# Selective layer by transposed squares and one up-and-select product; two head-by-head attentions prepared in halves, without filler products between heads

### What is the reference?

```python
def L0_attn(x):                       # layer 0, "rope": 16 query heads, 4 key heads of 16, causal
    q = rope((x @ q_a_w @ q_b_w))     # ranks: 256 -> 32 -> 256
    kv = x @ kv_a_w @ kv_b_w          # 256 -> 128 -> 4 heads x (16 of k, 16 of v)
    return softmax(q @ rope(k).T * 16**-0.5, causal) @ v @ out_w + out_b

def L1_ffn(x):                        # layer 3, selective: N = 8 experts, rank 8
    x_diff = x[:, None] - select_mean_diff[None, :, None]
    x_diff = x_diff / norm(x_diff, axis=3)
    score = (einsum('nds,bntd->bnts', select_weight, x_diff) ** 2).sum(-1)
    gate = sigmoid(imp_slope * (score - imp_center))
    scale, idx = gate.max(1), gate.argmax(1)
    low = einsum('btdh,btd->bth', lora_update[idx], x - debias_w[idx])
    return (1 - scale) * x + scale * (bias_w[idx] + einsum('btdh,bth->btd', lora_degen[idx], low))

def L3_attn(x):                       # layer 6, "bias": 16 heads of 16, causal, after an rmsnorm
    q, k, v = (xn @ w.T + b for w, b in ((wq, bq), (wk, bk), (wv, bv)))
    return softmax(q @ k.T * 16**-0.5, causal) @ v @ wo.T + bo
```

### What was edited?

The load of the stream no longer waits for the constants, which the first boundary waits for instead, and its 14 products of zeros are 7. Layer 0 waits for its weights in three groups, copies the two low-rank results out one by one, and rotates, splits, turns and copies the queries in halves; heads 0 and 1 are scored before the second half is turned. Layer 6 splits and turns keys in two parts, takes its value product apart around the first two scores, and moves the copy of the values and the cut of the stream behind them. In both, the product of zeros between heads is gone, the output bias is written ahead of the output product, and the tail goes tile by tile. The selective layer forms the squares in the transposed layout from `xT` (five experts on ScalarE, three on VectorE), sums them by products with a column of ones, makes the select and the up product as one of 128 columns with the debias folded into its shift, and multiplies the chosen rank and the one-hot row into one array that one turn and one down product (bias rows appended) finish.

```diff
--- before.py
+++ after.py
...
+                sp.dma_start(dst[:], core.d[name]).then_inc(core.constants, 16)
+            sp.wait_ge(loaded, 16)
 
...
         @block.tensor
         def _(pe):
             pe.wait_ge(filled, 1)
-            core.keep_busy(pe, core.psum[:, 0:BANK], 14)
...
 
     nt = core.nt
...
                 sp.wait_ge(weight_in, 16)
...
                 for n in range(nt):
...
 
         @block.scalar
         def _(act):
...
-            loads = [(w_qa, "q_a_w", "(k p) r -> p k r"), (w_qb, "q_b_w", None), (w_kva, "kv_a_w", "(k p) r -> p k r"),
-                     (w_kvb, "kv_b_w", None), (table, "rope", None)]
+            loads = [(w_kva, "kv_a_w", "(k p) r -> p k r"), (w_qa, "q_a_w", "(k p) r -> p k r"), (w_kvb, "kv_b_w", None),
+                     (table, "rope", None), (w_qb, "q_b_w", None)]
...
+        down = ("q_a_w", "kv_a_w")
+        up = ("q_b_w", "kv_b_w", "rope")
+        DOWN, UP = 32, 48
+        arrival = lambda name: down_in if name in down else up_in if name in up else loaded
...
+        LOADED = 16 * (len(loads) + len(bias_names)) - (DOWN + UP if rope else 0)
+        ONES, K_CLEAR, Q_CLEAR = 1, 2, 3
...
+        QC = CH // QB
+        OUT, TURNED, IDLE = (YB, TB + 1), (XB, TB), SB + 1
...
+        def k_turned(e, part):
+            return flat(kT[e][rows_of[e]][:, parts(part, KCH), :]), banks(part * KB // 2, KB // 2, rows_of[e])
+
+        def q_turned(u):
+            return flat(qT[:, u * QC:(u + 1) * QC, :]), ps[:, KB + u, :]
...
-            pe.wait_ge(loaded, LOADED)
-            pe.wait_ge(filled, ONES)
...
-            else:
-                with_bias(1, XB, core.xT, TPB).then_inc(k_ready, 1)
-                pe.wait_ge(x_cut, 1)
-                with_bias(0, YB, xqT, NQ).then_inc(q_ready, 1)
-                with_bias(2, OB, core.xT, TPB).then_inc(v_ready, 1)
-            core.keep_busy(pe, ps[:, TB + 1, :], 8)
-            pe.wait_ge(k_padded, 1)
-            turn(k_pad, range(KCH), TPB, 0, ktr_ready)
-            core.keep_busy(pe, ps[:, TB + 1, :], 9)
-            pe.wait_ge(q_padded, 1)
-            pe.wait_ge(v_sb, 1)
-            for e in range(2):
-                turn(q_pad, half(e), NQ, KB, qtr_ready)
...
-            core.keep_busy(pe, ps[:, YB, :], 3)
-            pe.wait_ge(kT_even, 1)
-            pe.wait_ge(kT_odd, 1)
-            pe.wait_ge(qT_sb, 1)
...
-            pe.wait_ge(qT_sb, 2)
+            if rope:
+                pe.wait_ge(down_in, DOWN)
+                for k in range(KC):
+                    last = pe.matmul(ps[:, YB, 0:S], w_kva[:, k, :], core.xT[:, k, :], start=k == 0, stop=k == KC - 1)
+                last.then_inc(low_ready, 1)
+                for k in range(KC):
+                    last = pe.matmul(ps[0:RQ, XB, 0:S], w_qa[:, k, :], core.xT[:, k, :], start=k == 0, stop=k == KC - 1)
+                last.then_inc(low_ready, 1)
+                pe.wait_ge(up_in, UP)
+                pe.wait_ge(low_sb, 1)
...
+                last.then_inc(k_ready, 1)
+                pe.wait_ge(low_sb, 2)
...
+                last.then_inc(q_ready, 1)
+                core.keep_busy(pe, ps[:, TB + 1, :], 7)
+                pe.wait_ge(k_padded, 1)
+                turn_k(0)
+                turn_k(1)
+                core.keep_busy(pe, ps[:, TB + 1, :], 4)
+                pe.wait_ge(q_padded, 1)
+                turn_q(0)
+                turn_q(1)
+                pe.wait_ge(loaded, LOADED)
+                pe.wait_ge(kT_even, 2)
+                pe.wait_ge(kT_odd, 2)
+                pe.wait_ge(qT_sb, 1)
+                score(0)
+                score(1)
+                pe.wait_ge(q_padded, 2)
+                turn_q(2)
+                turn_q(3)
+                pe.wait_ge(qT_sb, 2)
+            else:
+                pe.wait_ge(loaded, LOADED)
+                pe.wait_ge(filled, ONES)
+                for t in range(TPB):
+                    last = with_bias(1, XB, core.xT, t)
+                last.then_inc(k_ready, 1)
+                pe.wait_ge(x_cut, 1)
+                with_bias(0, YB, xqT, 0).then_inc(q_ready, 1)
+                core.keep_busy(pe, ps[:, TB + 1, :], 1)
+                for part in range(2):
+                    pe.wait_ge(k_padded, part + 1)
+                    turn_k(part)
+                pe.wait_ge(q_padded, 1)
+                turn_q(0)
+                turn_q(1)
+                with_bias(2, YB, core.xT, 0)
+                pe.wait_ge(kT_even, 1)
+                pe.wait_ge(kT_odd, 1)
+                pe.wait_ge(qT_sb, 1)
+                score(0)
+                score(1)
+                with_bias(2, YB, core.xT, 1).then_inc(v_ready, 1)
+                pe.wait_ge(kT_even, 2)
+                pe.wait_ge(kT_odd, 2)
             for h in range(NH):
                 if h + 2 < NH:
                     score(h + 2)
-                core.keep_busy(pe, ps[:, YB, :], 1)
                 pe.wait_ge(probs_ready, h + 1)
+                if h == 1:
+                    pe.wait_ge(qT_sb, QB - 1)
...
                 last.then_inc(pt_ready, 1)
+                if h == 1:
+                    pe.wait_ge(qT_late, 1)
+                    pe.wait_ge(v_sb, 1)
                 if h:
                     weigh(h - 1)
...
-            core.keep_busy(pe, ps[:, YB, :], 5)
...
+            pe.wait_ge(filled, ONES)
             for t in range(NQ):
+                pe.matmul(ps[:, OUT[t], 0:D], ones[:], biases[:, len(bias_names) - 1, :], start=True, stop=False)
+            core.keep_busy(pe, ps[:, IDLE, :], 2)
+            for t in range(NQ):
+                pe.wait_ge(o_sb, t + 1)
...
+                    last = pe.transpose(ps[:, TURNED[t], k * P:(k + 1) * P], o[:, t, k * P:(k + 1) * P], core.ident[:])
+                last.then_inc(ot_ready, 1)
+            core.keep_busy(pe, ps[:, IDLE, :], 1)
+            for t in range(NQ):
+                pe.wait_ge(ot_sb, t + 1)
+                for k in range(KC):
+                    last = pe.matmul(ps[:, OUT[t], 0:D], oT[:, k, t * P:(t + 1) * P], w_out[:, k, :], start=False, stop=k == KC - 1)
+                last.then_inc(out_ready, 1)
...
-                act.copy(qa[:], ps[0:RQ, YB, 0:S])
-                act.copy(kva[:], ps[:, YB, S:2 * S]).then_inc(low_sb, 1)
+                act.copy(kva[:], ps[:, YB, 0:S]).then_inc(low_sb, 1)
+                act.wait_ge(low_ready, 2)
+                act.copy(qa[:], ps[0:RQ, XB, 0:S]).then_inc(low_sb, 1)
...
+
+            if rope:
+                act.wait_ge(k_padded, 1)
+                act.copy(v[:], tiles(YB, 2 * NKV * HD).rearrange("p t (h c) -> p t h c", h=NKV)[:, :, :, HD:2 * HD]).then_inc(v_sb, 1)
+                for part in range(2):
+                    act.wait_ge(ktr_ready, part + 1)
+                    act.copy(*k_turned(1, part)).then_inc(kT_odd, 1)
+                    act.copy(*k_turned(0, part)).then_inc(kT_even, 1)
+                turned_q(0)
+                turned_q(1)
+                exponential(0)
+                turned_q(2)
+            else:
+                act.wait_ge(ktr_ready, 1)
+                act.copy(*k_turned(1, 0)).then_inc(kT_odd, 1)
+                turned_q(0)
+                act.wait_ge(ktr_ready, 2)
+                act.copy(*k_turned(1, 1)).then_inc(kT_odd, 1)
...
+            for h in range(1, NH):
+                exponential(h)
+            for t in range(NQ):
+                act.wait_ge(ot_ready, t + 1)
+                act.copy(oT[:, :, t * P:(t + 1) * P], ps[:, TURNED[t], 0:D].rearrange("p (k s) -> p k s", k=KC)).then_inc(ot_sb, 1)
+            for t in range(NQ):
+                act.wait_ge(out_ready, t + 1)
+                act.copy(core.y[:, t, :], ps[:, OUT[t], 0:D])
...
-            dve.wait_ge(filled, FILLED)
-            dve.wait_ge(loaded, LOADED)
-            if rope:
-                chain(dve.tensor_scalar(tableq[:], table[:], SC, None, ALU.mult))
...
+            def last_turned_q():
+                dve.wait_ge(qtr_ready, QB)
+                dve.tensor_copy(*q_turned(QB - 1)).then_inc(qT_late, 1)
...
-                chain(rotate(lambda e: kv[:, :, :, e:HD:2], table, lambda e: krv[:, :, :, :, e], NKV))
+                dve.wait_ge(up_in, UP)
+                chain(dve.tensor_scalar(tableq[:], table[:], SC, None, ALU.mult))
+                dve.wait_ge(k_ready, 1)
...
+                dve.wait_ge(filled, K_CLEAR)
...
+                for e in range(2):
+                    heads, chunks = parts(e, NH), parts(e, CH)
+                    chain(rotate(lambda i: q[:, :, heads, :, i], tableq, lambda i: qrv[:, :, heads, :, i], NH // 2))
+                    dve.wait_ge(filled, Q_CLEAR)
+                    for t in range(TPB):
+                        last = split(q_rot[:, t * NH + heads.start:t * NH + heads.stop, :],
+                                     q_pad[:, t, chunks].rearrange("p j two c -> p (j two) c"), HD, 2 * HD)
+                    last.then_inc(q_padded, 1)
+                maxima(0)
+                maxima(1)
+                last_turned_q()
...
```

(172 more changed lines are left out.)

205 lines of the change are left out of this document (84 added, 121 removed).

### What does the profiler show before the change?

One profiled execution on the slowest core, in us unless ns is written; L12 is line 12 of the kernel. 1 busy time (PEld: TensorE's weight loads), 2 busy tenths in 40 slices (PEclk: granted clock), 3 DMA queues, 4 the chain that ended last, 5 costly groups with the idle time before them and its releaser, 6 DMA issues. The chain is left out here.

```text
span 792.3 us, 17962 instructions; the slowest of 8 cores (777.4 to 792.3 us)
## 1 busy us (share of the span) xinstructions
PE 732.1 (92%) x7329; PEld 591.4 (75%) x7329; DVE 517.6 (65%) x1092; ACT 377.0 (48%) x832; POOL 131.4 (17%) x119
## 2 busy tenths in 40 slices
PE   7897999879999999999999997878899999899997
PEld 3684999456887888888888864734489999847685
DVE  1664998676686878778785323573378888666433
ACT  1543665335556566575655122430167676435231
POOL 2000000192225425150521102000000000020000
PEclk8999999889999999999999599898989999999999
DMA  2004672420110101110000003111236666169400
GB/s 51 1 1 134 147 177 57 142 63 5 59 56 8 63 22 63 42 63 22 22 3 22 1 22 119 46 41 33 102 97 192 182 186 184 58 164 260 147 1 7
DMA packets 54411, 60.76 MB, mean 77 GB/s; under 512 B 8389, under 2 KB 43834, under 8 KB 54202
## 3 DMA queue, kind: packets, MB, share of 16 engines
q1 hardware_dynamic: 54330, 59.62, 25.7%
HBM read 59.48 MB, written 0.13 MB: 75 GB/s over the span
## 5 line engine op out<-in xcount | busy, mean ns | idle before, releaser
L97 PE MATMUL psum<-blank 128*128 128x512 bf16 x349 | 104.4, 431 | 20.4 <-PEq L120 8.4
L97 PEld LDWEIGHTS psum<-blank 128*128 128x128 bf16 x349 | 35.7, 110 | 66.7 <-issue 36.1
L272 POOL TENSOR_TENSOR b_rstd<-b_ve,minus_half 128x2 f32<-128x2 f32 (+1 forms) x18 | 12.5, 697 | 421.0 <-DVE b_ve L222 419.2
L2417 DVE SCALAR_TENSOR_TENSOR dh_conv<-psum,dh_w,dh_conv 128x255 f32<-128x255 f32 (+2 forms) x144 | 60.1, 474 | 10.9 <-ACT dh_conv L2047 10.0
L531 PE MATMUL psum<-m_x_h,m_w_h 128*128 128x256 f32 x308 | 63.3, 287 | 0.0
L602 ACT ACTIVATE m_silu<-psum 128x256 f32<-128x256 f32 (+1 forms) x104 | 36.8, 355 | 55.4 <-PE psum L531 55.1
L531 PE MATMUL psum<-m_x_l,m_w_h 128*128 128x256 f32 x308 | 62.0, 283 | 0.0
L531 PE MATMUL psum<-m_x_h,m_w_l 128*128 128x256 f32 x308 | 62.0, 283 | 0.0
L531 PEld LDWEIGHTS psum<-m_x_h,m_w_h 128*128 128x128 f32 x308 | 48.2, 192 | 1.5 <-issue 0.3
L549 PE MATMUL psum<-m_w_h 128*128 128x256 f32 (+1 forms) x170 | 45.3, 296 | 3.5 <-DVE m_w_l L704 3.2
L531 PEld LDWEIGHTS psum<-m_x_l,m_w_h 128*128 128x128 f32 x308 | 48.0, 192 | 0.0
(11 more groups left out here) (419 smaller groups left out, 1758.6 us busy)
## 6 DMA issues: line engine op xcount, KB each, us to landing
m_w<-in_ffn SPq DMA_DIRECT2D x50, 384.0 KB, 3.9
m_w_all<-in_ffn SPq DMA_DIRECT2D x25, 256.0 KB, 4.2
m7w_w_all<-in_ffn SPq DMA_DIRECT2D x25, 256.0 KB, 3.9
dh_w<-in_w_head SPq DMA_DIRECT2D x8, 780.0 KB, 4.2
dh_w_gate<-in_w_gatehead SPq DMA_DIRECT2D x8, 384.0 KB, 3.2
dh_w_out<-in_w_ohead SPq DMA_DIRECT2D x8, 384.0 KB, 3.1
m_w_down<-in_ffn SPq DMA_DIRECT2D x19, 128.0 KB, 3.4
m7w_w_down<-in_ffn SPq DMA_DIRECT2D x19, 128.0 KB, 4.0
```

The costliest lines, as they stand in the source:

```text
L97: pe.matmul(bank, self.blank[:, 0:P], self.blank[:], start=True, stop=True)
L272: pool.tensor_tensor(rstd[:], ve[:], core.minus_half[:, 0:nt], ALU.pow).then_inc(pow_out, 1)
L2417: last = dve.scalar_tensor_tensor(dst, src, tap_of(g, m, c, TAPS - 1 - back), dst, ALU.mult, ALU.add)
```

### How fast was the old version?

| what | value |
|---|---|
| time, median of 3 runs | 790.52 us (788.72 to 791.86) |
| the profiled execution's own time | 794.27 us |
| its span on the slowest core (core 5) | 792.3 us |
| spans of the 8 cores | 777.4 to 792.3 us |
| mean granted TensorE clock of core 5 | 0.958 (others 0.970 to 0.979) |
| TensorE busy | 732.1 us (92%), 7329 products |
| VectorE busy | 517.6 us (65%) |
| ScalarE busy | 377.0 us (48%) |
| GpSimd busy | 131.4 us (17%) |
| products of zeros, line 97 | x349, 104.4 us, 431 ns each |

### What was expected?

Taken to be bound by a chain of layers, serial through TensorE, VectorE and ScalarE inside the touched stages. Savings of about 13, 6 and 8 us make about 27, kept as 24: 766 us, range 754 to 778.

### Did it help?

Faster: a run takes 1.1% less time than it did.

The changed kernel takes 780.9 us (median of 4 runs, 778.28 to 784.42) against 789.62 us for the kernel before beside it (788.13 to 791.86): a ratio of 0.9887, 95% interval 0.9859 to 0.9916. It is faster by 8.7 us, where 24 us were forecast, and lies above the range of the prediction.

A forecast was written before the change was run, and what follows sets the result against it.

The forecast's parts named there:

- The chain of layers sets the end: Whole kernel: layers form a chain, so what a touched stage saves or costs moves the end one for one.
- a serial chain through TensorE, VectorE and ScalarE: Inside the touched stages: this serial chain is the limit, not one engine's work.
- Layer 0 and the start give 13 us: Start and layer 0: earlier first product and first maximum, no zeros between heads, shorter tail; sum about 13 us.
- The earlier start and the early scores: Layer 0: earlier boundary about 2 us, fewer awaited loads about 3, halved queries and early first score 3 to 4.
- The tail: End of layer 0: a shorter tail gives 2 us.
- Layer 3 gives 6 us: Layer 3: shorter chain behind the winner, less norms that may end later; sum about 6 us.
- the term of the norms: Layer 3: norms by products load 64 blocks of weights and may end 1 to 2 us later.
- the shorter tail: Layer 3: the 11.2 us chain behind the winner shrinks to one turn, copy, down product and combination, about 3 us.
- Layer 6 gives 8 us: Layer 6: earlier first maximum, missing zeros 2.5 us and tail 1 us, less moved work; sum about 8 us.
- the moved value copy and stream cut: Layer 6: these take back 2 us of the about 6 us by which the first maximum comes forward.
- the missing zeros: Layer 6 head loop: dropping the zeros between heads gives 2.5 us, VectorE then limiting.
- The rival: Head loops and norms: without zeros the granted clock falls, half speed adds about 35 us, near 800 us; chance 0.04.

### Why was the prediction wrong?

The kernel took 780.9 us where 766 us were forecast; the kernel before took 789.6 us. The main cause is TensorE's granted clock, which in the changed kernel falls from 2.4 to 1.2 GHz in the layer of selective experts (layer 3) and in the second head-by-head attention (layer 6), and for a short while in the tail of the first (layer 0); in layer 6 a second limit stands beside it, the list of weight transfers that SyncE issues there. About 15 us of the forecast's 24 us went that way. With the norm products 128 columns wide instead of one, a product of zeros back between the heads of layer 6, and 18 of its transfers issued one layer later, the changed kernel took 763.75 us, a ratio of 0.9694 to the kernel before against 0.9887 without these edits; in the mean of the eight cores that brought back 15.5 us.

- **The chain of layers sets the end, so each layer's saving counts one for one: right. Inside the touched layers the limit is a serial chain through TensorE, VectorE and ScalarE: wrong for layer 6.** The differences of the layers add up to 8.0 us in the mean of the cores, and the mean span fell from 781.4 to 773.4 us. But a layer ends when the last engine ends its program, SyncE's included.

- **Layer 0 and the start give 13 us: right in mechanism, short by the clock in the tail.** They gave 11.2 us in the mean of the cores. The earlier start and the early scores brought the first maximum 8.7 us forward (28.6 to 19.9 us), where about 8.5 us were forecast. Without the zeros a head takes 1.31 us instead of 1.54 us, but the early heads wait for the second half of the queries, so the head loop gave 2.2 us, where 3 us were forecast. The tail gave 0.3 us, where 2 us were forecast: the clock fell in it on all eight cores, and behind the last maximum the layer took 10.0 us on the five cores with 3.4 us at the lower clock and 11.6 us on the three with 6.8 us, against 10.9 us before. On the one core of all the runs on which the clock held there, in the kernel with the wide norms and both edits of layer 6, it took 8.6 us, 2.3 us less than before, which is the forecast's 2. Core 5, from which the forecast was read, gave 12.6 us, since in the kernel before its clock was at the lower level for 6.8 us behind the wait for the loads, which happened on only three of eight cores.

- **Layer 3 gives 6 us: wrong in the term of the norms.** The forecast let the norm sums by products end 1 to 2 us later than the old norms. They ended 7.9 us later against the block's start (17.3 us behind it instead of 9.4 us on core 5). The clock went from 1.00 to 0.50 after 4.5 us in which TensorE counted as busy all the time, 2.7 us of it in products one column wide, and stayed there for 17.1 us; the later norm sums took 1.75 us each instead of 0.95 us, and the products of zeros behind them delayed the next step by 1.7 us. The 7 us that the shorter tail saved were lost with that, and the layer became 1.3 us longer in the mean. The cause is shown by the width: with 128 columns instead of one in the same 64 products, and the same weight loads, the clock stayed up, the layer took 25.6 us instead of 32.6 us in the mean, and the kernel's ratio went from 0.9887 to 0.9796. Against the 31.3 us before the change that is 5.7 us, the forecast's 6. There the norms ended 11.8 us after the block's start on every core: 2.4 us later than the old ones, so a little of the miss was the term's own size, and 5.5 of the 7.9 us on core 5 were the clock.

- **Layer 6 gives 8 us: wrong, because two limits were not seen.** The terms of the sum were about right where both limits are away. The first maximum came 7.0 us earlier, where 6 us were forecast. With the zeros back the head loop was 2.0 us longer than before on cores whose clock held, the 2 us that the forecast gave up for the moved value copy and stream cut, and the missing zeros gave 2.1 us where the clock held, against 2.5 us forecast. But the layer also carries 62 transfers for the next layer, which SyncE issues one by one in 39 to 43 us (676.79 to 719.73 us on core 3). In the kernel before the last issue ended within 3 us of the arithmetic on every core and was the last to end on three of eight, by 0.7 us at most, so it hardly showed as a wait. It was a floor under the layer. On the three cores where the clock held, the next layer started 9.0 to 11.3 us after the arithmetic was over. On the others the clock fell 4 to 6 us behind the first maximum, and a head took 1.52 us at half clock instead of 1.04 us with its zeros. The two limits are nearly equally long, so taking away one does nothing measurable for the slowest core: zeros back, 49.7 us for the layer and a ratio of 0.9886; transfers later, still 51.7 us on the worst core and 0.9874; both, 43.3 us and 0.9795. Against 50.0 us before the change that is 6.7 us with the zeros in; without them and with the transfers later, the four cores whose clock held took 41.7 to 42.9 us, the forecast's 8. Whether SyncE's issue or the DMA engines behind it set the pace of the list stays open: on core 3 the 16 DMA engines were busy for 0.88 of the stretch. Issuing 18 transfers later takes load off both.

- **The rival named the clock and gave it too little.** The forecast's strongest way to the slower side, with a chance of 0.04, was that the granted clock falls without zeros between heads, in both head loops and the norms, and adds 35 us. It fell in the norms on all cores and in the second head loop on five of eight; in layer 0's head loop it held. The zeros had been costed as 0.2 us of waste per head; their use, keeping the clock at its upper level in a loop with small products and gaps, had no term in the sum. The rival's time of 800 us was too high, as the clock held in layer 0's loop, and as layer 6 on the other cores grew no longer than SyncE's list made it anyway.

On what makes the clock fall, the page "TensorE: Matmul & The Clock Gate" of the Trainium skill, section "Why this matters for your kernels", advises against idle gaps between bursts of products. By that rule layer 3 had nothing to fear, and the trace does not agree: TensorE was counted busy for 4.50 of the 4.50 us before the fall on core 5, and with the products 128 columns wide the clock did not fall.

### What carries over to other kernels?

A TensorE that counts as busy in the profile does not always keep its clock: before replacing VectorE sums by products with a column of ones, or removing filler products, read the granted clock of that stretch, and try a wide moving operand where the weight loads already set the pace, as it cost 0.1 us for eight products here. Before shortening a layer's arithmetic, compare the end of every engine's program in it, the transfer list of SyncE above all, since a limit that ends at nearly the same moment hardly shows as a wait and becomes the floor. Where two limits are close, test them together as well as one by one, and look at the mean of the cores beside the slowest; on the slowest core each alone looked worth nothing here, and the pair was worth 7 us.

### What did the runs show of the hardware?

- Eight products with 128x128 weights took 0.95 to 1.05 us with a moving operand of one column and 1.05 to 1.16 us with 128 columns, both at the full clock. In the stretch of the norms the granted clock was 0.50 for 17.1 us with one column (13.7 us on one core), and 1.00 on all eight cores with 128. Which property of the narrow products the clock answers to is not shown.
- With two products of 512 columns of zeros after every eight narrow ones the fall came later, 18 to 20 us after the layer's start instead of 11 to 14 us, but still came on seven of eight cores. Identical instructions on core 1, where it did not come, took 27.7 us for the layer against up to 33.0 us.
- Behind the head loop of layer 0 the same instructions took 8.6 us with the clock at its upper level throughout (one core), 10.0 us with 3.4 us at the lower level and 11.6 us with 6.8 us.
- In the head loop of layer 6 one product of zeros per head kept the clock in the changed kernel on all eight cores, in each of three kernels that had it. It is no guarantee: in the kernel before, with the same product in the loop, the clock fell 1.4 to 1.6 us behind the first maximum on three of eight cores, for 3.4 or 6.8 us. Without it, the clock fell 4 to 6 us behind the first maximum on five of eight cores and held through the loop on three, with the same program. The same 3.6 us of the loop, with TensorE busy for 2.28 us, stood before the fall on core 5 (697.30 to 700.90 us) and passed without one on core 3 (689.20 to 692.80 us); what decides between them is not shown.
